# Three of 32 embedding tables looked up for half of the rows, and dot products computed on pairs of rows late in the kernel

**Profiler page.** How to read it: one execution, slowest core, us unless ns; L and a number is a source line. 1 busy time by engine, 2 the same in 40 slices (tenths; PEclk the granted TensorE clock), 3 DMA queues, 4 the chain that set the end, 5 groups by cost and what they waited for, 6 DMA issues and landing times.

```text
span 102.6 us, 1963 instructions; the slowest of 8 cores (100.8 to 102.6 us)
## 1 busy us (share of the span) xinstructions
PE 92.7 (90%) x711; PEld 86.7 (84%) x711; DVE 56.1 (55%) x129; ACT 53.9 (53%) x129; POOL 70.2 (68%) x113
## 2 busy tenths in 40 slices
PE   2999998989739999978999999999999998977992
PEld 2977887959549998867999999999999997975980
DVE  0009749896886889360534635687407143838220
ACT  6500069698496999926353553576443246333121
POOL 5687887878878788787887878878788784000000
PEclk9999999999985999999999999999999999999999
DMA  0999999999999999953132331322313223000000
GB/s 23 133 235 248 254 262 259 272 257 262 259 252 279 267 264 331 346 185 101 59 102 69 91 94 59 102 74 86 89 64 102 74 86 94 8 0 0 0 6 0
DMA packets 5365, 14.74 MB, mean 144 GB/s; under 512 B 1934, under 2 KB 1935, under 8 KB 5228
## 3 DMA queue, kind: packets, MB, share of 16 engines
q1 hardware_dynamic: 2860, 7.80, 30.0%
q0 software_dynamic: 2496, 6.82, 23.6%
HBM read 14.61 MB, written 0.00 MB: 142 GB/s over the span
## 4 chain that ended last, share of the span: by engine, by line
PE 50%; DMA 17%; ACT 11%; issue 7%; SPq 7%; DVE 5%; DVEq 0%
PE dots_ps L456 29%; DMA stage<-tbl 17%; PE bank L482 7%; PE xt_ps L382 7%; SPq L321 6%; DVE part_lo L600 4%; ACT bank L700 4%; PE bank L494 3%; ACT part_hi L700 3%; ACT XT L700 3%; PE bank L438 1%; PE bank L502 1%; ACT Z L700 1%; DVE XT L558 1%; PE xt_ps L473 1%
## 5 line engine op out<-in xcount | busy, mean ns | idle before, releaser
L361 POOL DMA_INDIRECT X<-joined,rows_sb x52 | 49.6, 954 | 14.8 <-issue 8.4
L456 PE MATMUL dots_ps<-XT 128*128 128x128 f32 x256 | 32.1, 277 | 1.2 <-issue 0.7
L456 PEld LDWEIGHTS dots_ps<-XT 128*128 128x128 f32 x256 | 30.1, 192 | 2.0 <-issue 1.1
L700 ACT ACTIVATE Z<-dots_ps 32x128 f32<-32x128 f32 x32 | 12.4, 387 | 15.8 <-PE dots_ps L456 14.6
L573 DVE COPY Z<-dots_ps 32x128 f32<-32x128 f32 x32 | 11.9, 372 | 13.7 <-PE dots_ps L456 10.5
L359 POOL MEMSET pace<- 128x320 f32 x51 | 19.3, 379 | 0.1
L700 ACT ACTIVATE part_hi<-stage 125x1024 fp32r<-125x1024 f32 x10 | 10.6, 1065 | 13.0 <-DMA stage<-tbl 12.2
L588 DVE TENSOR_TENSOR onehot<-dots_ps,row_of 125x1024 fp32r<-125x1024 f32 x12 | 14.3, 1216 | 5.3 <-PE dots_ps L410 4.7
L600 DVE TENSOR_TENSOR part_lo<-bank,part_hi 125x512 fp32r<-125x512 f32 x20 | 12.9, 685 | 7.6 <-ACT bank L700 2.7
L438 PE MATMUL bank<-onehot,part_hi 125*128 125x256 f32 x80 | 12.8, 305 | 2.8 <-ACT XT L700 2.3
L382 PE MATMUL xt_ps<-ident,X 128*128 128x128 f32 x100 | 15.1, 273 | 0.0
(11 more groups left out here) (47 smaller groups left out, 52.9 us busy)
## 6 DMA issues: line engine op xcount, KB each, us to landing
stage<-tbl SPq DMA_DIRECT2D x12, 448.0 KB
w_sb<-w SPq DMA_DIRECT2D x1, 1024.0 KB
X<-joined,rows_sb POOLq DMA_INDIRECT x52, 5.5
stage<-tbl SPq DMA_DIRECT2D x12, 52.0 KB
w_sb<-w SPq DMA_DIRECT2D x1, 512.0 KB
ids_sb<-ids SPq DMA_DIRECT2D x1, 52.0 KB, 1.8
XT<-ids_looked SPq DMA_DIRECT2D x1, 6.0 KB
dense_sb<-dense_ctx SPq DMA_DIRECT2D x1, 16.0 KB
```

Source lines behind the costliest of these rows:

```text
L361: pool.indirect_dma_start(X[:, g % X_RING, :], None, joined, bass.IndirectOffsetOnAxis(rows_sb[:, g:g + 1], 0)).then_inc(gathered[g], 16)
L456: last = pe.matmul(dots_ps[g % 2][:, place, :], rows, rows, start=(h == 0), stop=(h == HALVES - 1))
L700: return act.activation(dst, src, ACT.Copy)
```

**Starting point.**

| | before |
|---|---|
| time, median of 3 runs (lowest to highest) | 104.6 us (103.16 to 104.83) |
| time of the profiled execution | 104.29 us |
| span of its slowest core | 102.6 us |
| spans of its cores | 100.8 to 102.6 us |
| TensorE busy | 92.7 us (90%) |
| VectorE busy | 56.1 us (55%) |
| ScalarE busy | 53.9 us (53%) |
| GpSimd busy | 70.2 us (68%) |
| DMA | 14.74 MB, mean 144 GB/s |

**Reference program.**

```python
e = jnp.stack([tbl_0[ids[:, 0]], tbl_1[ids[:, 1]], ..., tbl_31[ids[:, 31]]], axis=1)   # [2048, 32, 256] float32
dots = jnp.einsum('bnd,bmd->bnm', e, e)
z = dots[:, iu, ju]                        # the 496 pairs above the diagonal
h = jnp.concatenate([z, dense_ctx], axis=1)   # 512 columns
h = jnp.maximum(h @ W_top1 + b_top1, 0.0)     # 512
h = jnp.maximum(h @ W_top2 + b_top2, 0.0)     # 256
y = h @ W_top3
```

**Change tried.** Five tables (1, 6, 18, 23, 24) are looked up for all 256 rows. Three more (25, 28, 31, called SWING) are gathered for the first tile and looked up for the second alone, so that the first tile has 27 gathered features and the second 24: 51 gathers, the first of which is a unit by itself. The SWING one-hots are the stationary operand of their matmuls, so that their result has rows on partitions and is copied, transposed and copied again; their six chunks are looked up after the dots of steps 8 to 13. From the group with index 11 on, the dots of a quad are two products of 64 x 64 for each half of the depth in place of one of 128 x 128. The last group is split in two, and the rings of gathered tiles and of table chunks shrink from 28 to 24 and from 8 to 7.

```diff
-LOOKED = (1, 6, 18, 23, 24, 25)
-N_LOOK = len(LOOKED)
-GATHERED = tuple(f for f in range(N_FEAT) if f not in LOOKED)
-F = len(GATHERED)
-
-SLOTS = GATHERED + LOOKED
+LOOKED = (1, 6, 18, 23, 24)
+SWING = (25, 28, 31)
+N_LOOK, N_SWING = len(LOOKED), len(SWING)
+GATHERED = tuple(f for f in range(N_FEAT) if f not in LOOKED + SWING)
+
+SLOTS = GATHERED + SWING + LOOKED
+F_OF_TILE = (len(GATHERED) + N_SWING, len(GATHERED))
+LOOK_SLOT = F_OF_TILE[0]
+SWING_SLOT = F_OF_TILE[1]
...
+ALL_CHUNKS = CHUNKS + 2 * N_SWING
...
-GATHERS = ROWS * F // P
-UNITS = GATHERS // 2
+GATHERS = sum(F_OF_TILE)
 UNIT = 2 * P
+UNITS = (GATHERS + 1) // 2
 LAST_UNIT = UNITS - 1
...
-assert UNITS * UNIT == ROWS * F
-X_RING = 28
+STAGE_RING = 7
...
+def unit_gathers(u):
+    return (0,) if u == 0 else (2 * u - 1, 2 * u)
+
+
+def unit_of(g):
+    return (g + 1) // 2
...
+def place_of(at):
+
+    if at < FIRST_TILE_END:
+        f = F_OF_TILE[0]
+        return at // f, at % f, f
+    f, at = F_OF_TILE[1], at - FIRST_TILE_END
+    return P + at // f, at % f, f
...
+X_RING = 24
...
-STAGE_RING = 8
...
-WARM_FIRST, WARM_IDS, WARM_LAST = 28, 8, 8
+WARM_FIRST, WARM_IDS, WARM_LAST = 20, 14, 8
...
+SWING_FROM = DOTS_FROM + 1
+SWING_AT = {SWING_FROM + k: CHUNKS + k for k in range(2 * N_SWING)}
+SWING_TAKE_AT = {SWING_FROM + 2 * n + 2: n for n in range(N_SWING)}
+SWING_STORE_AT = {SWING_FROM + 2 * n + 3: n for n in range(N_SWING)}
+SECOND_TILE_FROM = SWING_FROM + 2 * N_SWING + 1
...
-    whole = UNIT * min(step, UNITS) // F // QUAD
-    return whole if step >= UNITS else min(whole, QUADS_A_STEP * (step - DOTS_FROM + 1))
+    if step >= UNITS:
+        return QUADS
+    row, _, _ = place_of(unit_start(step))
+    whole = row // QUAD
+    if step < SECOND_TILE_FROM:
+        whole = min(whole, Q)
+    return min(whole, QUADS_A_STEP * (step - DOTS_FROM + 1))
...
+HALF_QUADS = place_of(unit_start(LAST_UNIT) + P)[0] // QUAD
...
+GROUP_STARTS = (*range(0, QUADS, GROUP), HALF_QUADS, QUADS)
+GROUPS = len(GROUP_STARTS) - 1
+GROUPS_UNTIL_TILE = (TILE_GROUPS, GROUPS)
+PAIR = 2 * N_FEAT
+PAIRED_FROM = 11
...
+            sp.dma_start(ids_row[:, :], ids_looked).then_inc(ids_row_landed, 16)
+            for q in range(ALL_CHUNKS):
                 load_chunk(q)
...
+            def look_up_swing(q):
+
+                n, c = divmod(q - CHUNKS, 2)
+                pe.wait_ge(hi_ready, q - SPLIT_CHUNK + 1)
+                pe.wait_ge(lo_ready, 2 * (q - SPLIT_CHUNK) + 2)
+                if c == 0 and n >= 2:
+
+                    pe.wait_ge(swing_stored, n - 1)
+                for r in range(CHUNK_TILES):
+                    for part in (part_hi, part_lo):
+                        last = pe.matmul(swing_sums(n), swing_onehot[q - CHUNKS][0:TABLE_P, r, :],
+                                         part[q % PART_RING][0:TABLE_P, r, :],
+                                         start=(c == 0 and r == 0 and part is part_hi),
+                                         stop=(c == 1 and r == CHUNK_TILES - 1 and part is part_lo))
+                last.then_inc(looked_up, HALVES)
+
+            def turn_swing(n):
+                pe.wait_ge(swing_taken, n + 1)
+                for h in range(HALVES):
+                    last = pe.transpose(banks[n % 2][:, h, :], swing_rows[n % 2][:, h * P:(h + 1) * P], ident[:, :])
+                last.then_inc(swing_turned, 1)
+
             def dots(first, end):
                 for q in range(first, end):
-                    g, place = divmod(q, GROUP)
+                    g, place, size = group_of(q)
+                    if q == Q:
+                        pe.wait_ge(swing_stored, N_SWING)
                     if q == 0:
+                        pe.wait_ge(swing_onehot_ready, 2 * N_SWING)
                         pe.wait_ge(looked_stored, HALVES * N_LOOK)
                     if g >= 2 and place == 0:
 
                         pe.wait_ge(z_by_dve, g - 1)
                         pe.wait_ge(z_by_act, g - 1)
                     for h in range(HALVES):
+                        if g >= PAIRED_FROM:
+                            for p in range(QUAD // 2):
+                                rows = XT[:, h, QUAD * q + 2 * p:QUAD * q + 2 * (p + 1), :].rearrange("p b f -> p (b f)")
+                                last = pe.matmul(dots_ps[g % 2][PAIR * p:PAIR * (p + 1), place, 0:PAIR], rows, rows,
+                                                 start=(h == 0), stop=(h == HALVES - 1))
+                            continue
                         rows = XT[:, h, QUAD * q:QUAD * (q + 1), :].rearrange("p b f -> p (b f)")
                         last = pe.matmul(dots_ps[g % 2][:, place, :], rows, rows,
                                          start=(h == 0), stop=(h == HALVES - 1))
-                    if place == GROUP - 1:
+                    if place == size - 1:
                         last.then_inc(dots_done, 1)
...
-                    if q % 4 == 3 and q // 4 + 2 < ID_PAIRS:
+                    if q % 4 == 3:
                         spread_ids(q // 4 + 2)
...
+                if step in SWING_TAKE_AT:
+                    turn_swing(SWING_TAKE_AT[step])
+                if step in SWING_AT:
+                    look_up_swing(SWING_AT[step])
...
-            first = GROUP * g % Q
+            first, size = GROUP_STARTS[g] % Q, GROUP_STARTS[g + 1] - GROUP_STARTS[g]
             for j in samples:
-                own = slice(N_FEAT * j, N_FEAT * (j + 1))
-                done = engine_copy(Z[own, :, first:first + GROUP].rearrange("p m q -> p q m"), dots_ps[g % 2][own, :, own])
+                lanes = slice(N_FEAT * j, N_FEAT * (j + 1))
+                at = N_FEAT * (j % 2) if g >= PAIRED_FROM else N_FEAT * j
+                done = engine_copy(Z[lanes, :, first:first + size].rearrange("p m q -> p q m"),
+                                   dots_ps[g % 2][lanes, 0:size, at:at + N_FEAT])
             return done
...
+            def make_swing_onehot(k):
+                n, c = divmod(k, 2)
+                dve.wait_ge(ids_spread, SWING_IDS_SPREAD[n])
+                rows = row_of[0:TABLE_P, CHUNK_TILES * c:CHUNK_TILES * (c + 1)].rearrange("p (r o) -> p r o", o=1)
+                each = swing_ids_ps[n][0:TABLE_P, :].rearrange("p (o b) -> p o b", o=1)
+                shape = [TABLE_P, CHUNK_TILES, P]
+                dve.tensor_tensor(swing_onehot[k][0:TABLE_P, :, :], each.broadcast_to(shape), rows.broadcast_to(shape),
+                                  ALU.is_equal).then_inc(swing_onehot_ready, 1)
+
+            def take_swing(n):
+
+                dve.wait_ge(looked_up, HALVES * (CHUNKS + 2 * n + 2))
+                if n >= 2:
+
+                    dve.wait_ge(swing_turned, n - 1)
+                dve.tensor_copy(swing_rows[n % 2][:, :], swing_sums(n)).then_inc(swing_taken, 1)
...
+                if SWING_ONEHOT_FROM <= step < SWING_ONEHOT_FROM + 2 * N_SWING:
+                    make_swing_onehot(step - SWING_ONEHOT_FROM)
+                if step in SWING_TAKE_AT:
+                    take_swing(SWING_TAKE_AT[step])
...
+                if step + 1 in SWING_AT:
+                    make_lo(SWING_AT[step + 1])
...
+            def store_swing(n):
+                act.wait_ge(swing_turned, n + 1)
+                copy(XT[:, :, P:ROWS, SWING_SLOT + n], banks[n % 2][:, 0:HALVES, :]).then_inc(swing_stored, 1)
```

More of the change, by code:

```diff
@@ L27 @@
 ROWS = TILES * P
-LOOKED = (1, 6, 18, 23, 24, 25)
-N_LOOK = len(LOOKED)
-GATHERED = tuple(f for f in range(N_FEAT) if f not in LOOKED)
-F = len(GATHERED)
-SLOTS = GATHERED + LOOKED
+LOOKED = (1, 6, 18, 23, 24)
[6 more added lines that the diff above has]
+SWING_SLOT = F_OF_TILE[1]
 ROW_TILES = 8
 CHUNKS = 2 * N_LOOK
+ALL_CHUNKS = CHUNKS + 2 * N_SWING
 CHUNK_TILES = ROW_TILES // 2
-GATHERS = ROWS * F // P
-UNITS = GATHERS // 2
+GATHERS = sum(F_OF_TILE)
 UNIT = 2 * P
+UNITS = (GATHERS + 1) // 2
 LAST_UNIT = UNITS - 1
+FIRST_TILE_END = P * F_OF_TILE[0]
 SPLIT_FROM = 1
@@ L46, with unit_start, unit_size @@
 PART_RING = 3
-assert UNITS * UNIT == ROWS * F
-X_RING = 28
+STAGE_RING = 7
+assert GATHERS % 2 == 1 and FIRST_TILE_END % UNIT == P
+def unit_start(u):
+    return 0 if u == 0 else P + UNIT * (u - 1)
+def unit_size(u):
+    return P if u == 0 else UNIT
+def unit_gathers(u):
[9 more added lines that the diff above has]
+X_RING = 24
 PACE = 320
 ONEHOT_RING = 4
-STAGE_RING = 8
 QUAD = P // N_FEAT
@@ L59 @@
 GROUP = 4
-GROUPS = QUADS // GROUP
 TILE_GROUPS = Q // GROUP
@@ L85 @@
 QUADS_A_STEP = 5
+SWING_FROM = DOTS_FROM + 1
[3 more added lines that the diff above has]
+SECOND_TILE_FROM = SWING_FROM + 2 * N_SWING + 1
+SWING_ONEHOT_FROM = 2
 def copied_at(step):
@@ L98, in quads_until, with group_of @@
         return 0
-    whole = UNIT * min(step, UNITS) // F // QUAD
-    return whole if step >= UNITS else min(whole, QUADS_A_STEP * (step - DOTS_FROM + 1))
+    if step >= UNITS:
[6 more added lines that the diff above has]
+HALF_QUADS = place_of(unit_start(LAST_UNIT) + P)[0] // QUAD
+assert QUADS - GROUP < HALF_QUADS < QUADS
```

(103 more changed lines are left out.)

**Effect.** Slower: a run takes 4.2% more time than it did.

| | before | after |
|---|---|---|
| time, median of 4 runs (lowest to highest) | 104.45 us (103.16 to 104.83) | 109.56 us (108.46 to 111.76) |
| ratio, with its 95% interval | | 1.0421 (1.0332 to 1.0511) |
| time of the profiled execution | 104.29 us | 108.85 us |
| span of its slowest core | 102.6 us | 107.1 us |
| TensorE busy on that core | 92.7 us | 92.7 us |

The change made the kernel 4.2% slower, about 4.4 us.

The account below looks back on a forecast made before the run. The prediction took TensorE to bound the kernel, GpSimd following closely. From 104.6 us, 2.5 more work - 0.5 idle replaced - 3.5 for pairs - 0.2 for the last copy gave -1.7 us: 102.8 us, range 100.6 to 105.8 us.

Parts of the forecast that it names:

- some risk: Dots stage: ScalarE and VectorE must split six late chunks between copies of dots, plus six more early one-hots on VectorE; unsized.
- added work on TensorE: Lookups and transposes: TensorE gets 2.5 us more work, about half a microsecond of it replacing idle time around the last lookups.
- the pairs: Dots of 20 late quads: 64-column products side by side in the array save up to 4.5 us; 3.5 us expected.
- the last copy: End of the dots: the last copy takes two quads in place of four, giving about 0.2 us.
- The room left by GpSimd: Gathers: the last ends five microseconds ahead of the last dots; one less moves GpSimd's end 1.6 us forward.
- The other side: Dots stage: paired products run in turn, late chunks each wait half a microsecond; about 109 us; chance of slower 0.21.

**Why the prediction was wrong.**

The forecast was 102.8 us, 1.7 us faster (its sum gives 102.9 us from the 104.6 us it started from); the median came to 109.56 us, with 108.46 and 108.85 us for the two runs that the ratio counts.

**The main cause.** Between the first and the last dots, where TensorE had hardly a gap in the kernel before, it now waits four times for ScalarE and VectorE, 4.5 us in all. Three of the waits are for the split of the late table chunks into a high and a low part, which ScalarE begins only behind its copies of the dots, or for the copies queued behind that split; the fourth is for the last looked-up rows to be stored, which ScalarE does behind two copies of dots and three of transposed rows. TensorE's busy time is 92.7 us before and after. From the first to the last dots a core takes 53.6 us with the change. With the split left out and TensorE's work untouched it takes 50.0 to 50.5 us, and the kernel 105.77 us in place of 108.7. With the last store moved forward as well seven cores take 49.0 to 49.8 us; the median core's span is then 101.7 us, against 101.2 us before and 106.3 us with the change.

**The step that failed.** The prediction named the two engines that must split the late chunks between their copies of dots as "some risk" and gave it no term in the sum. It should have had one. The kernel before shows 0.39 us for each of two copies of dots, 1.07 us for a high part, 0.60 us for a staged half and 0.69 us for each of two halves of a low part. One behind the other that is 3.8 us, against the 2.67 us that TensorE needs for a unit and five quads. The first late lookup waited 0.85 us on just that chain. The waits measured 4.5 us where the sum had nothing. With that term, the forecast's own 2.0 us of added work on TensorE, 2.5 us for the pairs and 0.2 us for the last copy, the sum is 104.6 + 2.0 + 4.5 - 2.5 - 0.2 = 108.4 us, close to the 108.7 us measured.

**TensorE's added work: right.** The six late lookups were put at 6.0 us and took 5.9; their transposes at 0.7 and took 0.7.

**The pairs: right in kind, high by 1.0 us.** Products of 64 columns were expected to overlap in the array and save 3.5 us. With the whole products put back the stretch of the dots took 56.1 us in place of 53.6, 2.5 us more (the kernel 112.35 us). Three paired quads take 0.85 us, 0.283 us each against 0.446, but each unit of transposes between them takes 0.58 or 0.59 us in place of 0.44. The Trainium skill, page "TensorEngine Tiling (Array Packing)", section "Key Properties", says that different tiles load weights and multiply in parallel and that a change of tiling mode drains the array; both rows agree with it.

**The room left by GpSimd: wrong.** The prediction took the last gather's end at 85.99 us for five microseconds of room ahead of the last dots. But a gather's rows land 2.8 us after it starts, and must then be transposed, copied and multiplied. With the pairs alone put into the kernel before, TensorE waited 1.1 us and 0.4 us for gathered rows on a core at a granted clock of 1.000, and the time was 0.8% above before (0.3 to 1.3%). So TensorE's savings alone could have brought little, and one gather less opens 1.6 us plus a shorter end. Even that opening was not used: with the change, no core's chain ends over the gathers.

**The other side.** It was put at about 109 us, from late chunks that each wait half a microsecond and pairs that run in turn. That the time came so close is in part luck: the waits were 4.5 us in place of 3.0 and fell on four places, one of them a store that it did not name, while the pairs did overlap and gave 2.5 us back.

**What stays open.** The waits account for the middle core. With nearly all of them gone (some 0.4 us stayed) the time, that of the slowest core, was still 1.5% above before (0.3 to 2.8%), no better than with the split alone left out. The dots of the eight cores then begin 3.1 us apart, against 1.8 us before, and all but three cores keep to within 0.4 us of the same 49.0 us from there, so that a late start passes to the end. What spreads the starts was not tried, and the smaller rings of gathered tiles and table chunks were not tested by themselves.

**What to carry to other kernels.**

When work moves into a stage that one engine bounds, cost its whole chain on the helper engines in program order, behind the copies they already do, and compare that with the time between two uses on the bounding engine; here a helper that was busy for 59% of the span was busy for 82% of the stretch that mattered. Two engines that finish close together make one limit: before counting a saving on one of them, follow the other's last item through landing, transpose, copy and use. A busy time that stays equal on a longer span says that waits are to be looked for first.

**What the runs showed of the hardware that was not expected.**

The float32 dots of 128 columns come every 0.111 us for each of their instructions (20 in 2.23 us), those of 64 columns every 0.035 us (24 in 0.85 us): a third of the time for half the columns. In the trace of the kernel after, the starts of the 64-column instructions show why: two start about 0.007 us apart, and the next two about 0.052 us later, so that the two products of a quad run side by side. The Trainium skill, page "TensorE: Matmul & The Clock Gate", section "LDWEIGHTS (loading the stationary operand)", puts a weight load at its columns divided by 1.2, in ns, by estimate 107 ns for 128 columns and 53 ns for 64. The spacing agrees with it, 0.111 us from one instruction of 128 columns to the next and 0.059 us from one pair of 64 columns to the next. The weight loads' own records are longer, 0.192 and 0.137 us on average, and overlap.
